# Attention with q and k turned once and stacked by DMA, heads in 64-row halves, and a full-array product ahead of each first-pass unit

### What does this kernel compute?

```python
x = x + 0.5 * ffn(layernorm(x))        # rms norm, silu(g) * u, down product
x = x + attention(layernorm(x))
x = x + 0.5 * ffn(layernorm(x))

def attention(x):
    q, k, v = split(clip(x @ w_qkv.T, -8, 8))
    q, k = layer_norm(q, q_ln_w, q_ln_b), layer_norm(k, k_ln_w, k_ln_b)   # over all 512 columns
    scores = (q @ k.T) * HEAD_DIM ** -0.5 + slope[head] * (key_pos - query_pos)
    probs = softmax(where(key_pos <= query_pos, scores, -inf))
    return (probs @ v).reshape(B, S, D) @ w_out.T
```

### What does the change do?

Queries and keys are normalised to z, turned once for each tile of 128 rows by TensorE (64 more turns of 128 columns), scaled and split into high and low parts on the way out, and kept in `staged`. The 24 turns of stacks in each step go. For each pair of steps (a quad of 8 heads), 16 DMAs now gather the parts and the position rows from SBUF and DRAM into `ring`, where one head fills 52 or 54 of 64 partitions. Two heads are multiplied at a time, one in each half of the array's rows, into two PSUM banks. A step has 6 first-pass units and 6 second-pass units of two banks each, which share three slots of two banks. The masks are added by products in both passes, 32 narrow products of 64 or 128 columns in each pass of a step. VectorE takes the maxima with one plain reduction a unit. The maxima are turned by one product and brought into the ring by two DMAs a step. Five of the eight v products move into the first two steps. Ahead of the scores of each first-pass unit, one bf16 product of 128 rows and 512 columns is written into the bank that the scores then overwrite.

```diff
+RINGS = 3
+SCORED = 52
+V_AT = {(0, 0): 3, (0, 2): 4, (0, 4): 5, (1, 0): 6, (1, 2): 7}
...
+CON_ROWS = 10
+QUAD_DMAS = 16 * 16
+ZS = 4
+PROBS = 4
+UNITS_A = ((3, (0,)), (3, (1,)), (2, (0,)), (2, (1,)), (1, (0, 1)), (0, (0, 1)))
+UNITS_B = ((0, (0,)), (0, (1,)), (1, (0,)), (1, (1,)), (2, (0, 1)), (3, (0, 1)))
+NU = 6
+B_OF_KC = ((0, 1), (2, 3), (4,), (5,))
...
+                b, i, p = Q // 4, Q % 4, phys_of(Q)
+                if Q == 0:
+                    sp.wait_ge(con_saved, 16)
+                    sp.wait_ge(qk_done, 2 * TILES)
+                elif Q == 2:
+                    sp.wait_ge(v_done, TILES)
+                elif Q >= RINGS:
+                    sp.wait_ge(b_filled, NU * (2 * (Q - RINGS) + 2))
+                sp.wait_ge(z_staged, TILES * (b + 1))
+                for e in range(2):
+                    heads = slice(2 * HD * i + HD * e, 2 * HD * i + HD * e + HD)
+                    for a, kinds in ((0, (0, 1, 0)), (1, (2, 2, 3))):
+                        for r, kind in enumerate(kinds):
+                            rows = slice(ROWS * e + HD * r, ROWS * e + HD * r + HD)
+                            sp.dma_start(ring[rows, p, a].bitcast(F32),
+                                         staged[b][heads, kind].bitcast(F32)).then_inc(quad_loaded[p], 16)
+                    rows = slice(ROWS * e + 3 * HD, ROWS * e + SCORED)
+                    sp.dma_start(ring[rows, p, 0].rearrange("p k s -> p (k s)").bitcast(F32),
+                                 con_rows[i, e, 0:4].bitcast(F32)).then_inc(quad_loaded[p], 16)
+                    rows = slice(ROWS * e + 3 * HD, ROWS * e + SHIFTED)
+                    sp.dma_start(ring[rows, p, 1].rearrange("p k s -> p (k s)").bitcast(F32),
+                                 con_rows[i, e, 4:CON_ROWS].bitcast(F32)).then_inc(quad_loaded[p], 16)
+            def load_shift(G):
+                p = phys_of(quad_of(G))
+                sp.wait_ge(m_taken, G + 1)
+                for e in range(2):
+                    rows = slice(ROWS * e + SCORED, ROWS * e + SHIFTED)
+                    sp.dma_start(ring[rows, p, 0, 2 * (G % 2):2 * (G % 2) + 2, :].bitcast(F32),
+                                 m_t[HD * e:HD * e + HD, G % 2, :].bitcast(F32)).then_inc(shift_loaded[G % 2], 16)
...
+            def attention_loads():
+                load_quad(0)
+                load_quad(1)
+                for s in range(1, NG + 1):
+                    load_shift(s - 1)
+                    if s == 1:
+                        load_quad(2)
+                    if s >= 4 and s % 2 == 0 and s // 2 + 1 < QUADS:
+                        load_quad(s // 2 + 1)
...
+            def z_low(n):
+                t, j = divmod(n, 2)
+                cols = slice(P * (t % QT), P * (t % QT) + P)
+                pool.wait_ge(z_hi_ready, n + 1)
+                nc.gpsimd.tensor_tensor(staged[t // QT][:, 2 * j + 1, :, cols],
+                                        y[:, 1 + n % 2, :].rearrange("p (k n) -> p k n", k=KC),
+                                        staged[t // QT][:, 2 * j, :, cols].bitcast(F32),
+                                        ALU.subtract).then_inc(z_staged, 1)
...
+            for n in range(2 * TILES):
+                t, j = divmod(n, 2)
+                act.wait_ge(z_turned, n + 1)
+                if n >= 2:
+                    act.wait_ge(z_staged, n - 1)
+                for k in range(KC):
+                    last = nc.scalar.activation(y[:, 1 + n % 2, k * P:(k + 1) * P], ps[:, z_bank(n), k * P:(k + 1) * P],
+                                                ACT.Identity, bias=wb[:, 2 * j + 1, k:k + 1],
+                                                scale=wb[:, 2 * j, k:k + 1])
+                last.then_inc(z_taken, 1)
+                act.wait_ge(z_taken, n + 1)
+                nc.scalar.activation(staged[t // QT][:, 2 * j, :, P * (t % QT):P * (t % QT) + P],
+                                     y[:, 1 + n % 2, :].rearrange("p (k n) -> p k n", k=KC),
+                                     ACT.Copy).then_inc(z_hi_ready, 1)
...
+            def take_shift(G):
...
+                nc.scalar.activation(m_t[0:2 * HD, G % 2, :], ps[0:2 * HD, TB, 0:P], ACT.Copy).then_inc(m_taken, 1)
...
+            def take_max(G, i):
+                qt, js = UNITS_A[i]
+                bank, w = 2 * slot_of_unit["A", G, i], P * (qt + 1)
+                dve.wait_ge(a_filled, NU * G + i + 1)
+                if len(js) == 1:
+                    scores, top = ps[:, bank:bank + 2, 0:w], row_max[:, G % 2, :, js[0], qt]
+                else:
+                    scores = ps[:, bank:bank + 2, 0:2 * w].rearrange("p e (j n) -> p e j n", j=2)
+                    top = row_max[:, G % 2, :, :, qt]
+                nc.vector.tensor_reduce(top, scores, mybir.AxisListType.X, ALU.max).then_inc(max_taken, 1)
...
+                if G >= 2:
+                    dve.wait_ge(m_turned, G - 1)
+                dve.wait_ge(max_taken, NU * (G + 1))
+                link(nc.vector.tensor_copy(split[:, :, 0, :], m))
+                nc.vector.tensor_tensor(split[:, :, 1, :], m, split[:, :, 0, :].bitcast(F32),
+                                        ALU.subtract).then_inc(m_ready, 1)
...
                 for _ in range(n):
-                    last = nc.tensor.matmul(ps[:, bank, :], ident_bf[:, :], mask[:, :], start=True, stop=True)
+                    last = nc.tensor.matmul(ps[:, bank, :], ident_bf[:, :],
+                                            ident_bf[:, :].unsqueeze(1).broadcast_to([P, 4, P]), start=True, stop=True)
...
+            def turn_z(n):
+                pe.wait_ge(z_ready, n + 1)
...
+                for k in range(KC):
+                    last = nc.tensor.transpose(ps[:, z_bank(n), k * P:(k + 1) * P], z[:, n % ZS, k * P:(k + 1) * P],
+                                               ident[:, :])
+                last.then_inc(z_turned, 1)
...
-            def fill(kind, j, G):
-                n = fill_no[kind, j, G]
-                if kind == "QB":
-                    pe.wait_ge(shift_ready, G + 1)
+                pe.wait_ge(piece_lo, piece_no[QK_PIECES[2 * j + 1]] + 1)
...
-                bank = fill_bank(kind, j, G)
...
+            for n in range(2 * TILES):
+                qk_product(n)
+                if n < AHEAD:
+                    turn(1, TILES - AHEAD + n)
+                if n >= 3:
+                    turn_z(n - 3)
+            for t in range(3):
+                v_product(t)
+                turn_z(2 * TILES - 3 + t)
...
+            def pass_a(G, i):
+                qt, js = UNITS_A[i]
+                p, w, slot = phys_of(quad_of(G)), P * (qt + 1), slot_of_unit["A", G, i]
+                if i == 0:
+                    pe.wait_ge(quad_loaded[p], quad_count(quad_of(G)))
+                slot_free(("A", G, i))
+                keep_warm(1, 2 * slot)
+                for n, j in enumerate(js):
+                    kb = block_of(G, j)
+                    for e in range(2):
+                        rows = slice(ROWS * e, ROWS * e + SCORED)
+                        nc.tensor.matmul(ps[:, 2 * slot + e, n * w:n * w + w], ring[rows, p, 0, kb, qt * P:(qt + 1) * P],
+                                         ring[rows, p, 1, kb, 0:w], start=n == 0, stop=False, skip_group_check=True)
+                for n in range(len(js)):
+                    for h in range(2):
+                        for e in range(2):
+                            rows = slice(ROWS * e, ROWS * e + ROWS)
+                            last = nc.tensor.matmul(ps[:, 2 * slot + e, (n + 1) * w - P + ROWS * h:(n + 1) * w],
+                                                    ident_half[rows, ROWS - ROWS * h:ROWS - ROWS * h + P],
+                                                    after_half[rows, 0:P - ROWS * h], start=False,
+                                                    stop=n == len(js) - 1 and h == 1, skip_group_check=True)
+                last.then_inc(a_filled, 1)
+            def pass_b(G, i):
+                kc, js = UNITS_B[i]
+                p, w, slot = phys_of(quad_of(G)), S - kc * P, slot_of_unit["B", G, i]
+                if i == 0:
+                    pe.wait_ge(shift_loaded[G % 2], 32 * (G // 2 + 1))
+                slot_free(("B", G, i))
+                for n, j in enumerate(js):
+                    kb = block_of(G, j)
+                    for e in range(2):
+                        rows = slice(ROWS * e, ROWS * e + SHIFTED)
+                        nc.tensor.matmul(ps[:, 2 * slot + e, n * w:n * w + w], ring[rows, p, 1, kb, kc * P:(kc + 1) * P],
+                                         ring[rows, p, 0, kb, kc * P:S], start=n == 0, stop=False,
+                                         skip_group_check=True)
+                for n in range(len(js)):
+                    for h in range(2):
+                        for e in range(2):
+                            rows = slice(ROWS * e, ROWS * e + ROWS)
```

(180 more changed lines are left out.)

656 lines of the change are left out of this document (280 added, 376 removed).

### Where does the old version spend its time?

The page is one execution under the profiler, slowest core; times in us unless marked ns, Lnnn a source line. Parts: engine busy times, 40 slices in busy tenths (PEclk is TensorE's granted clock), DMA queues, the critical chain, the costliest instruction groups (busy, mean ns, idle before and its releaser), DMA issues.

```text
span 815.0 us, 11270 instructions
## 1 busy us (share of the span) xinstructions
PE 789.0 (97%) x4236; PEld 605.4 (74%) x4236; DVE 369.3 (45%) x1005; ACT 246.1 (30%) x378; POOL 305.4 (37%) x349
## 2 busy tenths in 40 slices
PE   3999999999999999999999999998999999999998
PEld 2788888888887788566666666665888888888886
DVE  6422111122255888887777757774631211132111
ACT  4421210121101000367667636767422110011200
POOL 5475530165376225653131303004355540055500
PEclk9999999999999999999999999999999999999999
DMA  6122200031122200010000000001022210012011
GB/s 206 39 78 78 91 27 0 1 104 54 63 84 72 91 1 1 0 41 2 1 2 1 1 1 2 1 1 37 4 74 69 78 64 14 1 64 66 14 44 60
DMA packets 12582, 33.23 MB, mean 41 GB/s; under 512 B 1392, under 2 KB 1392, under 8 KB 12528
## 3 DMA queue, kind: packets, MB, share of 16 engines
q1 hardware_dynamic: 12528, 32.51, 12.1%
HBM read 30.41 MB, written 2.10 MB: 40 GB/s over the span
## 4 chain that ended last, share of the span: by engine, by line
PE 90%; DVE 3%; ACT 2%; issue 2%; POOL 2%; DMA 1%; SPq 0%; ACTq 0%; DVEq 0%
PE ps L998 21%; PE ps L996 21%; PE ps L997 21%; PE ps L1116 5%; PE ps L1173 5%; PE ps L1187 5%; PE ps L1210 5%; PE ps L1192 2%; PE ps L1155 1%; DMA x<-x_in 1%; PE ps L1162 1%; PE ps L1156 1%; PE ps L1015 1%; PE ps L1125 1%; POOL k_t L557 1%
## 5 line engine op out<-in xcount | busy, mean ns | idle before, releaser
L998 PE MATMUL ps<-xt_lo,gu_hi 128*128 128x512 f32 x448 | 176.5, 394 | 0.0
L996 PE MATMUL ps<-xt_hi,gu_hi 128*128 128x512 f32 x448 | 176.1, 393 | 0.2 <-issue 0.2
L997 PE MATMUL ps<-xt_hi,gu_lo 128*128 128x512 f32 x448 | 175.5, 392 | 0.0
L818 DVE TENSOR_TENSOR act_f<-ps,silu_g 128x512 f32<-128x512 f32 x56 | 38.7, 691 | 228.1 <-PE ps L998 136.2
L487 POOL TENSOR_TENSOR act_lo<-act_f,act_hi 128x512 fp32r<-128x512 f32 x56 | 72.5, 1294 | 177.0 <-ACT act_hi L609 176.5
L891 DVE CUSTOM_DVE_ANT_0 y<-ps,mask 128x128 f32<-128x128 f32 (+3 forms) x256 | 113.6, 488 | 47.7 <-PE ps L1173 46.3
L599 ACT ACTIVATE silu_g<-ps 128x512 f32<-128x512 f32 x56 | 33.5, 598 | 302.6 <-PE ps L998 302.5
L996 PEld LDWEIGHTS ps<-xt_hi,gu_hi 128*128 128x128 f32 x448 | 84.1, 188 | 19.6 <-issue 1.2
L997 PEld LDWEIGHTS ps<-xt_hi,gu_lo 128*128 128x128 f32 x448 | 84.1, 188 | 19.2
L998 PEld LDWEIGHTS ps<-xt_lo,gu_hi 128*128 128x128 f32 x448 | 84.1, 188 | 18.5
L996 PE MATMUL ps<-wd_hi,act_hi 128*128 128x512 f32 x224 | 87.7, 391 | 0.0
(11 more groups left out here) (105 smaller groups left out, 1104.6 us busy)
## 6 DMA issues: line engine op xcount, KB each, us to landing
raw<-w_gu SPq DMA_DIRECT2D x28, 512.0 KB, 3.2
raw<-w_down SPq DMA_DIRECT2D x28, 256.0 KB, 2.6
raw<-w_qkv SPq DMA_DIRECT2D x6, 512.0 KB, 3.3
x<-x_in SPq DMA_DIRECT2D x8, 256.0 KB, 7.5
out<-x SPq DMA_DIRECT2D x8, 256.0 KB, 2.0
raw<-w_out SPq DMA_DIRECT2D x2, 512.0 KB, 5.1
cq<-con_q SPq DMA_DIRECT2D x1, 384.0 KB, 5.5
ck<-con_k SPq DMA_DIRECT2D x1, 384.0 KB, 6.1
```

The source lines that it names most:

```text
L818: nc.vector.tensor_tensor(act_fs[f][:, n % 2, :], ps[:, 2 + n % 2, :], silu_gs[f][:, n % 2, :], ALU.mult).then_inc(act_f_ready, 1)
L996: nc.tensor.matmul(dst, w[0], v[0], start=first, stop=False)
L997: nc.tensor.matmul(dst, w[1], v[0], start=False, stop=False)
L998: return nc.tensor.matmul(dst, w[0], v[1], start=False, stop=last)
```

### How long did it take before?

| | before |
|---|---|
| time, median of 3 | 816.84 us |
| span of the profiled execution | 815.0 us |
| TensorE busy | 789.0 us (97%) |
| VectorE busy | 369.3 us (45%) |
| ScalarE busy | 246.1 us (30%) |
| GpSimd busy | 305.4 us (37%) |
| TensorE's share of the chain that ended last | 90% |
| granted TensorE clock | 9 tenths or more in all 40 slices |
| mean DMA rate | 41 GB/s |

### Faster or slower?

Change in run time: +2.5%.

The changed kernel took 838.97 us (835.01 to 840.14, 4 runs) against 817.73 us of the kernel before in the same job. The ratio is 1.0248, with a 95% interval of 1.0223 to 1.0274: slower by 21 us, where 39 us faster had been forecast. The profiled execution took 835.01 us, the fastest of the four; the other three had a slightly lower mean clock (0.961 to 0.967, against 0.969), so what the profile shows is a little less than the median pays.

What follows compares the result with a forecast made beforehand. TensorE was taken to bound attention: steps of 10 us for 12.99 save 48 us over 16 steps, the last two a little more, less some 8 us for q and k turns and 4 us of waiting: 778 us, range 755 to 820.

Steps and rivals of the forecast that it cites:

- waiting on the first gathers: Ahead of attention: 4 us of waiting for the first gathers, set against the 48 us saved.
- late gathers: In attention, a way to slower: a quad's gathers come late; steps of 15 us give about 850 us; slower at 0.21.
- half-array and narrow products would not keep the clock up: In attention, a way to slower: TensorE's clock not at full level; steps of 15 us, about 850 us; slower at 0.21.
- Side by side: Attention scores: two heads in two halves of the array's rows overlap, each pass from 2.5 to 3 us to about 1.4.
- 9.3 us of TensorE: An attention step: TensorE's work with the remaining turns, about 9.3 us; with waits between units 10 us.
- the scores: Scores in an attention step: each pass falls from 2.5 to 3 us to about 1.4.
- the masks: Mask products in an attention step: they grow to 1.0 us in each pass.
- the probabilities by v: Probabilities by v in an attention step: they stay at 2.7 us.
- The full-array products: Added products in an attention step: they cost 6 times about 0.22 us.
- The feed-forward layers: Outside attention: the feed-forward layers stay as they are, so the sum is made over attention alone.

### Why was the prediction wrong?

The forecast was 778 us, 39 us faster; the kernel took 838.97, 21 us slower.

**The main cause is the gathers into the ring, which come too late for the steps.** Attention got 14.6 us longer in the profile (from 309.1 to 323.6 us, q and k products to the next layer's start), although its steady steps fell from 12.99 to 11.66 us. TensorE waits 23.1 us for the ring in four waits, of 9.9, 8.2, 2.1 and 2.9 us, and behind each of them its clock stays at 1.2 GHz, which loses another 20.0 us: 43 us in all. Here the maxima are the row maxima of a step's scores, which two small DMAs bring into the ring, and a quad is the data of 8 heads, for two steps. With the second step's maxima DMAs issued ahead of the third quad's gathers, and nothing else changed, the kernel took 824.56 us; with the five later quads not gathered either (the kernel then leaves out those heads' q and k, and TensorE's work stays as it was), 818.66, the time of the kernel before. These two runs give back 20.3 of the 43 us, and nearly all of the 21 us by which the changed kernel is slower. The rest (the wait ahead of attention, one for the third quad, and the clock behind both) is read from the traces and was not taken away by a run.

**Which step of the prediction failed.** It took 4 us for waiting on the first gathers (measured: 9.9), put nothing into its sum for the later ones, for the maxima behind them or for the clock behind a wait (measured: 13.2 us of waiting and 20.0 us of low clock), and named late gathers only among the ways to a slower outcome. It never priced a quad. The diff had all that was needed: 12 DMAs of 128 KB and four smaller ones for each pair of steps, 1.74 MB, all in one queue in order, with the small DMAs of the maxima behind them. In the trace a quad occupies the queue for 16.6 us, about 105 GB/s, against 23.3 us for a pair of steps. But it can't use all of the 23.3: the queue first waits for the maxima of the step before. The fourth quad's first gather is issued at 394.88 us, and TensorE, after a wait of 2.1 us, starts on it at 414.24, 19.4 us later. A shorter step would only have met this bound sooner.

**What bounds a quad.** Mostly the moving of the bytes, with the issue some way behind. With later gathers a quarter as wide, and as many of them, the queue needs 9.1 to 10.3 us a quad, and the kernel took 818.18 us. With half of each quad issued from GpSimd's queue that kernel took 834.32 us: the rate reaches 131 GB/s, where one queue reaches 98 to 107, the first two quads are through only about 3 us of some 33 earlier, and the wait for the second step's maxima is still 7.7 us. The DMA engines' share is 0.88 to 1.0 in most of these windows, with one queue or two. The Trainium skill ("DMA: Bandwidth & Descriptors", section "Issuing engines are not separate DMA queues") says that all issuers share the same 16 DMA engines, so that a second issuer saves only issue time. The trace agrees in the main: SyncE's six gathers took 8.8 us to issue behind GpSimd's, and 5.7 alone. That the rate rose by a quarter is more than the sentence leads one to expect; no row here says why.

**The clock was mentioned, but mostly on the wrong ground.** Among the ways to a slower outcome the prediction feared that half-array and narrow products would not keep the clock up. They can: with only three quads gathered and without the full-array products the kernel took 799.31 us, and in its profile the steps of 10.37 us, which wait for no DMA, run at full clock. That profile is of an execution of 796.2 us; two of the four took 802.4 and 807.4 us with a lower mean clock, so it stays open whether the clock holds there every time. In the changed kernel itself, all of the 20.0 us stands behind the waits. A wait of 2.1 us ending at 414.24 us was followed by 10 us at half clock; four waits of 0.95 us on the projection's update were followed by none. With the low clock behind them the four waits for the ring cost about twice their length (43 us for 23), and the short ones more (7.2 us for the 2.1).

**Side by side works.** Two products of 512 columns in the two halves of the rows take 0.32 to 0.34 us up to the start of what follows, where two second-pass products over the whole array took 0.52 to 0.57 (in the kernel before, at 418.67 and 416.73 us). The Trainium skill ("TensorE: Matmul & The Clock Gate", Part 3 on packing small matmuls) says that small matmuls placed in different tiles of the array run concurrently; the trace agrees in kind, though two of these are not twice as fast. Here is part of a step of the changed kernel (start us, duration, line, target and source, shape, xcount):

```profile
436.98 1.05 PE L1255 MATMUL ps<-probs,vext 128*17 128x512 f32 x8
437.96 0.39 PE L1035 MATMUL ps<-ident_bf 128*128 128x512 bf16 x1
438.28 0.50 PE L1194 MATMUL ps<-ring 52*128 52x256 f32 x4
438.62 0.34 PE L1200 MATMUL ps<-after_half,ident_half 64*128 64x128 bf16 x8
...
441.94 0.50 PE L1194 MATMUL ps<-ring 52*128 52x512 f32 x2
442.28 0.26 PE L1200 MATMUL ps<-after_half,ident_half 64*128 64x128 bf16 x4
442.38 0.48 PE L1216 MATMUL ps<-ring 54*128 54x512 f32 x2
442.70 0.26 PE L1223 MATMUL ps<-before_half,ident_half 64*128 64x64 bf16 x4
```

**The step was sized too short.** The prediction had 9.3 us of TensorE and took 10 with waits; it is 11.66. By distances between starts the scores take 3.7 us (2.8 forecast) and the masks 2.6 (2.0 forecast), the probabilities by v 2.66 as forecast. The full-array products fill 1.92 us between starts, but only 1.29 us of a step goes when they are taken out, the 1.3 forecast; in the rest TensorE then waits for the row maxima. At 1.66 us a step the short sizing is 27 us over 16 steps, the second largest term of the miss.

**The terms do not add up exactly.** The forecast amounts to about 270 us of attention in the profile (309.1 less 39), and it took 323.6, 53 more. The waits (19 us beyond the 4 forecast), the low clock (20) and the longer steps (27) come to 66. So, by this estimate, the parts of attention outside its steady steps were some 12 us shorter than forecast; where is not known.

**The full-array products cost more than they give here.** Without them the changed kernel took 824.71 us, 14.3 less; with the later gathers gone, they cost 19.4 us (818.66 against 799.31). In the first case part of what they free returns as waits for the ring (27.5 us in place of 23.1) and as low clock (30.0 in place of 20.0).

**The feed-forward layers did not stay as they were.** The second one took 6.6 us longer in the profile (254.3 against 247.7), at full granted clock and with no waits; the q and k products begin 3.0 us earlier than before. Windows of the kernel before, and of the changed one, in the same stretch of the second layer:

```profile
640.00:680.00 40.00, 40.00 (x178) 33.14 (x177) 6.98 (x11) 6.70 (x12) 19.24 (x12) 1.00 0.19 60
```

```profile
640.00:680.00 40.00, 40.00 (x173) 32.24 (x172) 8.69 (x15) 7.83 (x14) 22.71 (x14) 1.00 0.22 73
```

The same 128x512 products start 173 times in 40 us in place of 178. The profiles of all six variants of the changed kernel show 173 or 174 in this window, so it belongs to the program and not to one execution. The traffic of the DMAs in the window is not the reason either: at 9 GB/s in place of 73, in the kernel with three quads and no full-array products, it is 173 all the same. The change places nearly every buffer at a new address; whether that is the reason was not tried.

### What carries over to other kernels?

When work is moved from an engine to DMAs, price the DMAs of one step like an engine's: count them, their bytes and the queue's order, and compare with the new, shorter step. Put a small transfer that is needed soon ahead of a large one that is needed later; here that alone was worth 14 us. Before products are added to hold TensorE's clock, see in the traces of more than one execution whether it falls in steps that wait for nothing.

### What was not expected of the hardware?

- A wait of 2.1 us cost 10 us at half clock, about 5 us of work, and 2.9 us of waiting 13 us. Full-array products in the steps didn't shorten this: behind a wait of about 2 us or more inside attention, the stretch below full clock held 10 to 16 us of work with them and 12 to 14 without. Behind the wait ahead of attention, where dense 128x512 products followed, it held only 4 to 6.
- DMAs between partitions of SBUF, 16 rows of 8 KB each, moved 98 to 107 GB/s from one queue and 131 from two in windows of 8 to 10 us, at a DMA engine share of 0.95 to 0.97. A weight load of 512 KB from memory lands in 3.2 us, which is 164 GB/s.
- The same feed-forward products ran 2.8% slower (173 against 178 starts in 40 us) with the granted clock at full level in both.
